# First stage of a Mamba, Fourier, attention and mixture-of-experts block: plain fp32 products in place of split fp32r products

## What was changed

In the first stage the operands of the projection, the Fourier product and the dt and B products are kept as single fp32 tiles and multiplied by plain fp32 products. The splits of the weights and of the activations go away; so do the low-part subtractions on VectorE. ScalarE's copy out of a narrow PSUM tile now frees that tile, and each narrow tile has its own semaphore. The host pads `w_x`, `w_dt` and `w_bp`, so that fewer and larger loads bring them. The second state tile `hs` gets memory of its own instead of that of `w_in`.

```diff
-        w_in_hi = sb("w_in_hi", [P, DK, 2 * DI], F32R)
-        w_in_lo = sb("w_in_lo", [P, DK, 2 * DI], F32R)
...
-        xt1 = [sb(f"xt1_{n}", [P, DK, SEQ], F32R) for n in ("hi", "lo")]
-        xt2 = [sb(f"xt2_{n}", [P, DK, SEQ], F32R) for n in ("hi", "lo")]
+        xt1 = sb("xt1", [P, DK, SEQ])
+        xt2 = sb("xt2", [P, DK, SEQ])
...
-        hs = [sb("hs", [P, SEQ]), w_in[:, 0, :]]
-        xp = sb("xp", [P, SEQ], F32R)
+        hs = [sb(f"hs{i}", [P, SEQ]) for i in range(2)]
+        xp = sb("xp", [P, SEQ])
...
-            for q in range(4):
-                sp.dma_start(w_x[:, :, 32 * q:32 * q + 32], a["w_x"]).then_inc(s_w, 16)
+            sp.dma_start(w_x[:], a["w_x"]).then_inc(s_w, 16)
+            sp.dma_start(w_dt[:], a["w_dt"]).then_inc(s_w, 16)
+            sp.dma_start(w_bp[:], a["w_bp"]).then_inc(s_w, 16)
...
-            for q in range(4):
-                sp.dma_start(w_dt[32 * q:32 * q + NST, :], a["w_dt"]).then_inc(s_w, 16)
-            for q in range(4):
-                sp.dma_start(w_bp[32 * q + NST:32 * q + 2 * NST, :], a["w_bp"]).then_inc(s_w, 16)
...
             def turn(xn, use, n):
 
                 q, k = n // 2, n % 2
-                pe.wait_ge(s_nf, use + 1)
+                pe.wait_ge(s_nf[n % 2], use + 1)
...
-                            last = split3(pe, out[:, toks], (w_in_hi[:, k, cols], w_in_lo[:, k, cols]),
-                                          (xt1[0][:, k, toks], xt1[1][:, k, toks]), k == 0, k == DK - 1)
+                            last = pe.matmul(out[:, toks], w_in[:, k, cols], xt1[:, k, toks],
+                                             start=(k == 0), stop=(k == DK - 1))
...
-                w = w_dt_s if kind == DT else w_bp_s
+                w = w_dt if kind == DT else w_bp
...
-                        last = split3(pe, bank(t // 2)[:, (t % 2) * DM:(t % 2 + 1) * DM],
-                                      (xt2[0][:, k, cols], xt2[1][:, k, cols]), (fm_hi[:, k, :], fm_lo[:, k, :]),
-                                      k == 0, k == DK - 1)
+                        last = pe.matmul(bank(t // 2)[:, (t % 2) * DM:(t % 2 + 1) * DM], xt2[:, k, cols], fm[:, k, :],
+                                         start=(k == 0), stop=(k == DK - 1))
...
-            nc.scalar.copy(w_in_hi[:], w_in[:]).then_inc(s_ws, 1)
-
-            nc.scalar.copy(w_dt_s[:], w_dt[:]).then_inc(s_ws, 1)
-            nc.scalar.copy(w_bp_s[:], w_bp[:]).then_inc(s_ws, 1)
...
-            def high(xt, use, n, ready):
+            def keep(xt, use, n):
                 act.wait_ge(s_nr, use + 1)
-                nc.scalar.copy(xt[0][:, n % 2, (n // 2) * CH:(n // 2 + 1) * CH], bank(n)[:]).then_inc(ready, 1)
+                nc.scalar.copy(xt[:, n % 2, (n // 2) * CH:(n // 2 + 1) * CH], bank(n)[:]).then_inc(s_nf[n % 2], 1)
...
-                    nc.scalar.copy(xp[:, h * CH:(h + 1) * CH], bank(h)[:]).then_inc(s_xph, 1)
+                    nc.scalar.copy(xp[:, h * CH:(h + 1) * CH], bank(h)[:]).then_inc(s_nf[h], 1)
...
-            def low(xt, n, high_ready, count):
-                dve.wait_ge(high_ready, count)
-                cols = slice((n // 2) * CH, (n // 2 + 1) * CH)
-                nc.vector.tensor_tensor(xt[1][:, n % 2, cols], bank(n)[:], xt[0][:, n % 2, cols].bitcast(F32),
-                                        ALU.subtract).then_inc(s_nf, 1)
...
-                for h in range(2):
-                    dve.wait_ge(s_xph, b * 2 + h + 1)
-                    cols = slice(h * CH, (h + 1) * CH)
-                    for rows in (slice(32, 64), slice(96, 128)):
-                        ins = nc.vector.tensor_tensor(xp[rows, cols], bank(h)[rows, :], xp[rows, cols].bitcast(F32),
-                                                      ALU.subtract)
-                    ins.then_inc(s_nf, 1)
...
-                    if ahead and c in (1, 2):
-                        for n in (2 * (c - 1), 2 * (c - 1) + 1):
-                            low(xt1, n, s_hi1, 4 * b + 4 + n + 1)
```

More of the change, by code:

```diff
@@ L82, in mamba_and_fourier @@
         w_bp = sb("w_bp", [P, DI])
-        w_dt_s = sb("w_dt_s", [P, DI], F32R)
-        w_bp_s = sb("w_bp_s", [P, DI], F32R)
         b_dt = sb("b_dt", [P, NC_])
@@ L91, in mamba_and_fourier @@
         at = sb("at", [P, 2, DK, DM])
-        fm_hi = sb("fm_hi", [P, DK, DM], F32R)
-        fm_lo = sb("fm_lo", [P, DK, DM], F32R)
+        fm = sb("fm", [P, DK, DM])
         f_bias = sb("f_bias", [P, DM])
@@ L131, in mamba_and_fourier @@
         s_x = [sem(f"x_loaded{b}") for b in range(BATCH)]
-        s_wz = sem("weight_pads_zeroed")
-        s_ws = sem("weights_split")
         s_fpe = sem("fourier_products")
@@ L153, in mamba_and_fourier @@
         s_nr = sem("narrow_ready")
-        s_nf = sem("narrow_free")
-        s_hi1 = sem("xt1_high_ready")
-        s_hi2 = sem("xt2_high_ready")
+        s_nf = [sem(f"narrow_free{i}") for i in range(2)]
         s_xc = sem("xc_ready")
@@ L164, in mamba_and_fourier @@
         s_u = sem("u_ready")
-        s_xph = sem("xp_high_ready")
         s_clamp = sem("clamp_ready")
@@ L180, in mamba_and_fourier, with bank_use @@
         XP, TURN1, TURN2, FOUR, NARROW = 0, 2, 6, 10, 14
-        NW = 20
+        NW = 12
         def narrow_use(b, kind, n, ahead):
             return 4 + b * NARROW + kind + n - (0 if ahead or kind < TURN2 else 4)
+        def bank_use(b, kind, n, ahead):
+            return 2 + b * (NARROW // 2) + (kind + n - (0 if ahead or kind < TURN2 else 4)) // 2
         def bank(use_parity):
@@ L210, in _ @@
             sp.dma_start(f_bias[:], a["f_bias"].rearrange("(o d) -> o d", o=1).broadcast_to([P, DM])).then_inc(s_w, 16)
-            sp.wait_ge(s_wz, 2)
             sp.wait_ge(s_half, 3)
-            for q in range(4):
-                sp.dma_start(w_dt[32 * q:32 * q + NST, :], a["w_dt"]).then_inc(s_w, 16)
-            for q in range(4):
-                sp.dma_start(w_bp[32 * q + NST:32 * q + 2 * NST, :], a["w_bp"]).then_inc(s_w, 16)
             for i, rows in enumerate((gate, dec)):
@@ L230, in _ @@
         def _(pool):
-            nc.gpsimd.memset(w_dt[:], 0.0).then_inc(s_wz, 1)
-            nc.gpsimd.memset(w_bp[:], 0.0).then_inc(s_wz, 1)
             nc.gpsimd.memset(half[:], -0.5).then_inc(s_half, 1)
@@ L241, in _ @@
             nc.gpsimd.tensor_tensor(rstd1[:], veps1[:], half[:], ALU.pow).then_inc(s_rs1, 1)
-            pool.wait_ge(s_w, 16 * (NW + 1))
+            pool.wait_ge(s_w, 16 * NW)
             with pool.Fori(0, BATCH) as b:
@@ L266, in _ @@
                 pe.matmul(narrow[h % 2][:, 0:BIAS_W], emb_b[:, h % 2, :], hot[:], start=True, stop=True).then_inc(s_br, 1)
-            pe.wait_ge(s_w, 16 * (NW + 1))
+            pe.wait_ge(s_w, 16 * NW)
             for part in range(2):
@@ L285, in _ @@
             last.then_inc(s_fpe, 1)
-            pe.wait_ge(s_fev, 4)
-            pe.wait_ge(s_ws, 6)
+            pe.wait_ge(s_fev, 3)
             def turn(xn, use, n):
                 q, k = n // 2, n % 2
-                pe.wait_ge(s_nf, use + 1)
+                pe.wait_ge(s_nf[n % 2], use + 1)
                 for j in range(4):
@@ L334, in turn_next @@
                 for n in (2 * q, 2 * q + 1):
-                    turn(xn1, narrow_use(b, TURN1, n, True), n)
+                    turn(xn1, bank_use(b, TURN1, n, True), n)
             def turn_body(b, ahead):
@@ L342, in turn_body @@
                 for h in range(2):
-                    pe.wait_ge(s_nf, narrow_use(b, XP, h, ahead) + 1)
+                    pe.wait_ge(s_nf[h], bank_use(b, XP, h, ahead) + 1)
                     for c in range(NC_):
@@ L347, in turn_body @@
                     last.then_inc(s_nr, 1)
-                pe.wait_ge(s_nf, narrow_use(b, XP, 1, ahead) + 1 + 2)
+                for h in range(2):
+                    pe.wait_ge(s_nf[h], bank_use(b, XP, h, ahead) + 2)
                 for c in range(NC_):
@@ L360, in turn_body @@
                 if ahead:
-                    pe.wait_ge(s_nf, narrow_use(b, TURN1, 3, ahead) + 1 + 2)
+                    for n in (2, 3):
+                        pe.wait_ge(s_nf[n % 2], bank_use(b, TURN1, n, ahead) + 2)
                     for c in range(AHEAD):
@@ L366, in turn_body @@
                 for n in range(4):
-                    turn(xn2, narrow_use(b, TURN2, n, ahead), n)
-                pe.wait_ge(s_nf, narrow_use(b, TURN2, 3, ahead) + 1 + 2)
+                    turn(xn2, bank_use(b, TURN2, n, ahead), n)
+                for n in (2, 3):
+                    pe.wait_ge(s_nf[n % 2], bank_use(b, TURN2, n, ahead) + 2)
                 for t in range(NB):
                     if t % 2 == 0:
-                        pe.wait_ge(s_nf, narrow_use(b, FOUR, t // 2, ahead) + 1)
+                        pe.wait_ge(s_nf[t // 2 % 2], bank_use(b, FOUR, t // 2, ahead) + 1)
                     for k in range(DK):
                         cols = slice(t * P, (t + 1) * P)
-                        last = split3(pe, bank(t // 2)[:, (t % 2) * DM:(t % 2 + 1) * DM],
```

(40 more changed lines are left out.)

## The program it belongs to

```python
def mamba(x, W_in, conv_w, W_x, W_dt, b_dt, W_Bp, D_param, W_out):
    xz = x @ W_in                                   # 256 -> 2 * 512
    xc, z = jnp.split(xz, 2, axis=-1)
    u = silu(causal depthwise conv of xc, 4 taps)
    dt_raw, B_raw = jnp.split(u @ W_x, 2, axis=-1)  # 512 -> 2 * 16
    dt = jnp.clip(softplus(dt_raw @ W_dt + b_dt), 0.0001, 1.0)
    ub = u * (B_raw @ W_Bp)
    h[t] = h[t - 1] * (1.0 - dt[t]) + ub[t]         # scan over the tokens
    return ((h + D_param * u) * silu(z)) @ W_out

def fourier(x, w, bias):
    return real(ifft(fft(x) @ w)) + bias

x = x + mamba(layernorm(x), ...)
x = x + fourier(layernorm(x), ...)
x = x + attention(layernorm(x), ...)                # not touched
x = x + experts(layernorm(x), ...)                  # not touched
```

## Baseline

| | |
|---|---|
| time, median of 3 runs | 2380.14 us (2378.15 to 2383.38) |
| span of the profiled execution (its only recorded time) | 2379.1 us |
| TensorE busy, products | 1960.6 us (82%) |
| VectorE busy | 1494.2 us (63%) |
| ScalarE busy | 1232.4 us (52%) |
| first 420 us: TensorE, VectorE, ScalarE busy in 60.00 to 120.00 us | 42.75, 35.17, 30.19 us |
| the same in 120.00 to 180.00 us | 51.09, 40.26, 21.03 us |
| granted TensorE clock, share of full, in the same two stretches | 0.75, 0.94 |

### One profiled run, no edit

One profiled execution on the slowest core, in us unless ns is written; L12 is line 12 of the kernel. 1 busy time (PEld: TensorE's weight loads), 2 busy tenths in 40 slices (PEclk: granted clock), 3 DMA queues, 4 the chain that ended last, 5 costly groups with the idle time before them and its releaser, 6 DMA issues. The chain is left out here.

```text
span 2379.1 us, 40695 instructions
## 1 busy us (share of the span) xinstructions
PE 1960.6 (82%) x10738; PEld 1609.2 (68%) x10739; DVE 1494.2 (63%) x3450; ACT 1232.4 (52%) x2773; POOL 659.1 (28%) x765
## 2 busy tenths in 40 slices
PE   7787685469899889999889989889989870999991
PEld 4465473358778777778777778778778640888881
DVE  5566676347778877777877777877778753122212
ACT  2533422147667666667666667667667630233330
POOL 1112222223332332332332332332332315000005
PEclk9797897589999999999999999999999985999996
DMA  8000000042422422422422432432422205333225
GB/s 274 0 0 0 0 0 0 24 98 50 98 71 45 99 71 47 99 71 45 98 72 47 95 71 48 95 72 49 98 71 45 45 4 189 102 104 114 87 85 153
DMA packets 87254, 168.42 MB, mean 71 GB/s; under 512 B 18839, under 2 KB 62648, under 8 KB 85688
## 3 DMA queue, kind: packets, MB, share of 16 engines
q1 hardware_dynamic: 72648, 152.83, 24.9%
q0 software_dynamic: 3072, 8.39, 1.1%
q10 hardware_dynamic: 11376, 5.41, 0.9%
HBM read 134.21 MB, written 21.89 MB: 66 GB/s over the span
## 5 line engine op out<-in xcount | busy, mean ns | idle before, releaser
L898 POOL TENSOR_SCALAR probs<-probs,recip 128x128 f32<-128x128 f32 (+7 forms) x512 | 383.7, 751 | 930.8 <-DVE recip L1128 930.2
L1036 ACT ACTIVATE probs<-scores,low 128x128 f32<-128x128 f32 (+7 forms) x512 | 381.7, 746 | 138.5 <-DVE low L1123 78.1
L1123 DVE CUSTOM_DVE_ANT_0 scores<-scores,near 128x128 f32<-128x128 f32 (+7 forms) x512 | 390.2, 762 | 12.9 <-PE scores L951 6.1
L1044 ACT CAST pt_hi<-turned 128x512 fp32r<-128x512 f32 (+2 forms) x640 | 333.3, 521 | 120.1 <-PE turned L961 109.9
L1133 DVE TENSOR_TENSOR pt_lo<-turned,pt_hi 128x512 fp32r<-128x512 f32 (+2 forms) x640 | 385.2, 607 | 12.4 <-ACT pt_hi L1044 9.5
L961 PE MATMUL turned<-ident,probs 128*128 128x128 f32 x2304 | 383.3, 275 | 7.3 <-DVE pt_lo L1133 6.8
L980 PE MATMUL outs<-pt_hi,v 128*128 128x512 f32 (+2 forms) x640 | 283.6, 443 | 84.1 <-DVE o_t L1139 55.5
L961 PEld LDWEIGHTS turned<-ident,probs 128*128 128x128 f32 x2304 | 285.0, 141 | 60.3 <-DVE pt_lo L1133 18.7
L950 PE MATMUL scores<-k_hi,q 128*128 128x512 f32 (+2 forms) x768 | 285.4, 372 | 23.5 <-issue 14.7
L951 PE MATMUL scores<-k_lo,q 128*128 128x512 f32 (+2 forms) x768 | 264.9, 353 | 0.0
L981 PE MATMUL outs<-pt_lo,v 128*128 128x512 f32 (+2 forms) x640 | 235.8, 368 | 0.0
(11 more groups left out here) (223 smaller groups left out, 3556.5 us busy)
## 6 DMA issues: line engine op xcount, KB each, us to landing
weights<-in_w_moe SPq DMA_DIRECT2D x41, 2048.0 KB
k_hi<-k_hi SPq DMA_DIRECT2D x96, 256.0 KB, 2.9
k_lo<-k_lo SPq DMA_DIRECT2D x96, 256.0 KB, 4.3
w_raw<-in_w_qkv SPq DMA_DIRECT2D x16, 768.0 KB, 4.5
near<-bias_rows SPq DMA_DIRECT2D x64, 128.0 KB, 2.1
q_swap<-q SPq DMA_DIRECT2D x32, 256.0 KB, 4.9
q<-q SPq DMA_DIRECT2D x32, 256.0 KB, 4.2
q<-q_swap SPq DMA_DIRECT2D x32, 256.0 KB, 3.0
```

Of the source, the lines that this page charges most:

```text
L898: nc.gpsimd.tensor_scalar(rows[:], rows[:], recip[:, n:n + 1], 1.0, ALU.mult, ALU.mult).then_inc(s_nm, 1)
L1036: nc.scalar.activation(probs[g][r][:], scores[n % 2][:, 0:width], ACT.Exp, bias=low[:, n:n + 1], scale=-1.0, accum_out=total[:, n:n + 1]). ...
L1044: nc.scalar.copy(hi[:, cols], turned[m % 2][:, out]).then_inc(s_th, 1)
L1123: nc.vector.tensor_tensor_reduce(cols, cols, near[n // NB][:, SEQ - width:], 1.0, 3.0e38, ALU.add, ALU.min, low[:, n:n + 1]).then_inc(s_lo ...
```

## Expected

No engine full; the first stage is a chain of TensorE, ScalarE and VectorE turns, about 92 us per batch. 9.2 - 5.4 = +3.8 us per batch, about +15 us in four, plus 5 us for clock risk: 2400 us, range 2383 to 2428.

## Timing with the edit

Change in run time: +0.82%.

The changed kernel takes 2398.94 us (median of 4 runs, 2397.82 to 2405.8) against 2379.64 us before (4 runs, 2378.15 to 2383.38): ratio 1.0082, 95% interval 1.0065 to 1.0099, so 0.8% slower. The profiled execution, the longest of the four, has a span of 2404.0 us.

The account below looks back on a forecast made before the run.

Parts of the forecast that it names:

- projection of chunks 2 and 3: First stage, input projection of chunks 2 and 3: plain products take longer, 2.2 us per batch after overlap.
- projection of the chunks ahead: First stage, input projection of the chunks ahead: plain products take longer, 2.0 us per batch after overlap.
- five dt and B pairs: Four dt pairs and the first B pair lie on the path: 5 x 0.73 = 3.6 us longer per batch.
- subtraction for xp: VectorE's subtraction at xp goes away, giving back 1.4 us per batch.
- subtractions among the scans: VectorE gives back two pairs of subtractions of 1.28 us among the scans per batch.
- subtractions before the Fourier product: VectorE gives back about 1.4 us of subtractions before the Fourier product per batch.
- The price of a plain product: TensorE, higher clock: estimated 0.87 us per plain fp32 product of 512 columns, against 0.69 us for the fp32r triple.
- a chance to stay at the lower clock: dt and B pairs: 1.85 us more each, about 37 us in all; less likely than not, 5 us added.
- The Fourier term: First stage, Fourier product: plain products add about 1.4 us per batch.
- The strongest way to a faster kernel: Busier TensorE holds the higher clock through xp and Fourier products, some 3.5 us per batch; loads end earlier; about 2372 us.

## Looking back

### Why the prediction was right, and where its terms were not

The forecast was 2400 us and slower; measured were 2398.94 us against 2379.64 us. The main cause: the plain fp32 products of the input projection are longer than the three fp32r products they replace, and TensorE's projection lies on the chain. Sixteen of them take 13.90 us, 0.87 us each, against 0.69 us for a triple; in the stretch of the chunks projected ahead for the next batch TensorE is busy without a pause, 12.40 us before and 15.13 us after. With the projection alone put back to split operands the first stage ended at 438.15 us, against 456.23 us with the change and 436.48 us before: 18.1 of 19.75 us. With the projection as the only product changed it ended at 450.36 us, against 436.65 us with no product changed: 13.7 us. So the projection carries 14 to 18 us. With the projection split, the plain dt, B and Fourier products together cost the first stage only 438.15 - 436.65 = 1.5 us. That is a loss and a gain: with the dt and B products alone put back to fp32r the stage ended 10.47 us earlier than with the whole change, with the Fourier product alone put back 2.96 us later. The three parts, each undone alone, add to 25.6 us and not to 19.75, so they are not independent; each stage end is that of one execution, and the product with `w_x`, which the change does not touch, moves it by up to 3 us each time it runs.

The steps, for the first batch (from VectorE's first clamp of dt to the same in the next batch, 91.84 us before and 95.84 us after):

| step of the prediction | forecast | measured |
|---|---|---|
| projection of chunks 2 and 3 | +2.2 us | +2.19 us |
| projection of the chunks ahead | +2.0 us | +2.73 us |
| five dt and B pairs | +3.6 us | +4.00 us, less 0.78 us by a shorter wait of the first scan |
| Fourier product | +1.4 us | -0.72 us |
| subtraction for xp, the result of the product with `w_x` | -1.4 us | -1.30 us |
| subtractions among the scans | -2.6 us | -0.53 us |
| subtractions before the Fourier product | -1.4 us | -1.58 us |
| sum | +3.8 us | +4.0 us |

- The price of a plain product was estimated as 0.87 us for 512 columns, from the product with `w_out`; it was 0.87 us.
- The dt and B pairs were given a chance to stay at the lower clock, at 37 us in all. They did not: before, the granted clock was 0.50 in that stretch, level 1.2 GHz, with TensorE busy 4.89 of 8.56 us; after, it was 1.00, level 2.4 GHz, with 7.94 of 11.61 us, and a pair took 1.98 to 1.99 us. With only dt and B put back to fp32r it was 0.50 again. The Trainium skill, "TensorE: Matmul & The Clock Gate", Part 1, says that in the kernels measured for it the clock gate let through only half or all of the pulses. That agrees: each clock record in the traces of this case is 0.50 or 1.00.
- The Fourier term had the wrong sign: +1.4 us were forecast, -0.72 us came (7.70 to 6.98 us). The forecast is about what the plain products cost over split ones when neither waits: 6.98 us against some 5.7 us for 48 fp32r products that start 0.118 us apart (an estimate). It left out a wait: the second half of the product needs VectorE's sum of the first half, and that came behind a convolution of 3.91 us and the subtractions. The clock is not the reason: with the Fourier product alone put back, it took 7.71 us at a granted 1.00, and 7.70 us before at 0.81. With plain products and the subtractions put back unused it took 8.34 us at 1.00. So the plain products cost 0.63 us here, and the subtractions that went away gave back 1.36 us, on top of the 1.58 us in front of the product. Where the lower clock lasted longer it did count: a later split product took 8.40 us at 0.64. What lowered the clock before is not settled: with the old pause of 5.2 us put back in front of plain products it stayed at 1.00, and with split products behind that pause it was 1.00 in one batch and 0.64 in the next.
- The term for the scans was taken at its busy time, and that failed. A subtraction that ran while GpSimd multiplied cost almost nothing. Without it the scan overlaps with GpSimd for 1.07 us and takes 3.21 instead of 2.29 us. With the subtractions put back, their results unused, the scans took 2.29 us again and the stretch 19.12 us, against 18.60 us without them. The Trainium skill, "SBUF — State Buffer", section "Who interferes with whom", says that a VectorE instruction with two SBUF inputs contends with a GpSimd instruction that reads SBUF, and one with at most one SBUF input does not, outside VectorE's two-port modes. That agrees: the scan reads two tiles of SBUF, the subtraction one tile of SBUF and one of PSUM, and its pair took 1.28 us beside GpSimd.
- These two misses, 2.1 us each way, cancelled. The total was right partly by chance: 15 us were summed for four batches and 5 us added for a lower clock in dt that did not come. The three inner batches took 4.00, 6.08 and 3.75 us more, the rest of the last batch 2.49 us, and the way to the first clamp of dt 3.43 us where about nothing was forecast; there the product with `w_x` took 10.19 us at a granted 0.72. In the second inner batch the kernel before had that product at 7.13 us, the changed one at 8.83 us. Over the four batches it took 33.61 us before and 36.68 us after: 3.1 of the 19.75 us that no term of the sum holds.
- The strongest way to a faster kernel was that TensorE would hold the higher clock through the product with `w_x`. It did not: after the change that product took 10.19 us in the first batch and 8.83 us in each of the others, against 8.83, 8.83, 7.13 and 8.82 us before. At the higher clock it took 7.13 us, so the price of 7 us was right. The 2372 us given for that way do not follow from its own price: 3.5 us in each of four batches lead from some 2395 to 2381 us, and the other 9 us were left to earlier loads without a row. The changed loads gave nothing that shows: with all the products split again the first stage ended within 0.17 us of before.

Open: why the untouched stages behind took 1583 to 1608 us in kernels that differ only in the first stage. It goes with the time at TensorE's lower clock, 191 to 236 us, but what sets that was not tried. What sets the clock of the product with `w_x`, 7.13 to 10.19 us, is open too.

### What to carry to other kernels

A plain fp32 product replaces three fp32r products at a loss where TensorE's products are the chain (0.87 against 0.69 us for 512 columns here), and one fp32r product at a larger one; count the splits that go away only by what they hold up. An instruction that fills another engine's turn is worth what the next instruction would lose to that engine, not its own length: look at what will overlap when it is gone. It can be worth more, too, when a third engine waits for what is queued behind it: the subtractions in front of the Fourier product were busy for 2.6 us in the first batch and cost 2.9 us. Judge a change in one stage by where that stage ends in the trace, because the stages behind can move the total by as much (1583 to 1608 us here, longer with more time at TensorE's lower clock).

### What was not expected of the hardware

- A scan of 1024 elements on VectorE took 2.29 us alone and 3.21 us when it started 1.07 us before the end of GpSimd's multiplication.
- The same eight plain products of 512 columns (the product with `w_x`) took 7.13, 8.83 or 10.19 us after a pause of 3.08 us, in stretches with granted clocks of 1.00, 0.82 and 0.72.
- The dt stretch went from a granted 0.50 to 1.00 when its pairs became longer between the same pauses of 1.2 us, so a pair of plain products took 1.99 us where the fp32r pair had taken 1.22 us at the lower clock.
